# Two-layer attention and mixture-of-experts kernel: float16 parts for layer 1, one fused phase for its norm and preparation, folded head scale in the first attention

## The chip, the cores and the metric

One core of a Trainium2 chip runs the whole program in one launch. The metric is the device time of that launch in microseconds (us); lower is better. Engines are named as in the profile: PE (TensorE), DVE (VectorE), ACT (ScalarE), POOL (GpSimd), SP (SyncE, which only issues DMAs here). A "batch" or "row" is one of 8 sequences of 512 tokens with 128 features; as a tile it is 128 partitions x 512 float32.

## The reference, cut to what matters

```python
x = L0_attn_x                                  # [8, 512, 128]
xn = layernorm(x)
x = x + L0_attn(xn) + L0_ffn(xn)               # L0_ffn ends in a layer norm z (gain g2, bias be2) of y + moe(y)
xn = layernorm(x)
x = x + L1_attn(xn) + L1_ffn(xn)

# L0_attn: 16 heads; q and k are amplitude * (cos, sin) of a phase, 16 numbers a head
scores = (q_cos @ k_cos + q_sin @ k_sin) / sqrt(8) * exp(score_log_scale)[head]     # causal softmax, then @ v @ Wo.T
# L1_attn: q = xn @ Wq.T + bq, k = xn @ Wk.T + bk, v = xn @ Wv.T + bv, 8 numbers a head
scores = q @ k / sqrt(8)                       # causal softmax, then @ v @ Wo.T + bo
# L1_ffn: each token goes to its 2 best of 8 experts by the logits xn @ gate_w.T
```

## The kernel before, in words

The program is a list of phases that run one after the other: setup, mix0 (norm and the small attention of layer 0's feed-forward branch), route0, prepare0, experts0, attend0, norm1, route and prepare for layer 1, experts1, attend1. Every phase is one block with an instruction stream for each engine, written out by hand with semaphores, and all engines meet between phases. No scheduler orders anything: an engine does what its stream says in that order. `in_steps` (line 140) runs a step function for t = 0, 1, ...: the first steps written out, the middle ones in a hardware loop, the last ones written out. In step t each engine works on several units at once (t, t-1, t-2, ...), so the depth of the software pipeline stands in the code as `active(t, k, ...)`.

**attend** (line 1596) treats 32 units in each layer, each one batch and a group of 4 heads; four units make a row. In a unit PE computes all scores a first time (L1862, with a mask product L1874), DVE takes each query's maximum (L1986 to L1992) and splits it into two half-width parts (L2002, L2004), PE turns these (L1882), a DMA puts them into two more rows of q, and the second score product (L1894) then has the maximum already subtracted. ACT takes exp of it (L1820 in layer 1; in layer 0 L1825, whose scale is a column of `hscale` for each head, so five chunk pairs take 12 instructions a unit), POOL masks the diagonals (L1782), PE multiplies with v (L1907) and turns the result (L1915), DVE divides (L2018, L2022). At the end of a row the context is turned (L1921), copied by ACT (L1839), projected (L1927), and added by DVE into x_sum (L2035). Layer 0 does more: once a row, one unit later, it finishes layer 0's feed-forward branch. POOL adds y and the gathered expert rows, DVE takes statistics (L331 to L336), POOL raises them to -1/2 (L344), DVE normalises with four instructions (L350), POOL applies gain and bias (`second_gain`, L1757 and L1761), SP stores z. The unit with this work is called the z unit here.

**norm1** (line 808) loads z, adds x_sum, normalises on DVE (L350), keeps xn in `k.y` (ACT, L875) and the sum in x_sum (ACT, L873), turns xn (PE, L900) and computes the gate logits (L892). **route** (line 1248) turns the logits of all tokens into a destination row for each of the 2 x 32 tiles of token copies (`rank_row`). **prepare(…, 1)** (line 906) copies xn (ACT, L1069), turns it again (PE, L1105; ACT, L1062), projects v, q and k (L1118, L1135, L1136), and splits q and k into three bfloat16 parts each: q by L1220, k by ACT L1076, then five DVE passes L1181 to L1193 over 128x1024. v is kept by L1202. SP stores the parts in six slots of 8 rows a head (12 DMAs a batch, L970). Meanwhile POOL issues the 64 indirect DMAs of `scatter` (L804) that write each token copy, times its gate share, to its expert's rows. **experts1** begins with a load of these rows (L1438).

## Time and profile before

| what | value |
| --- | --- |
| median of 3 runs | 1462.8 us (1457.19 to 1467.2) |
| the profiled execution | 1460.39 us, span of its trace 1458.6 us |
| mean granted PE clock in it | 0.851 of full |
| busy share of the span | PE 71%, DVE 59%, ACT 49%, POOL 40% |
| attend0, from the trace | 451 to 790 us |
| norm1 | 790.6 to 828.1 us |
| route for layer 1 | 829.3 to 853 us |
| preparation for layer 1, with its scatter | 853.9 to 983.4 us |
| attend1 | 1163 us to the end |

The stretches of the table are read off the first and last instruction of each phase. Row starts and durations in the rows below are in us from the start of the span; a mean of one is in ns. A bracket at a row's end is the engine's idle time just before it and what ended it; "issue" means that nothing the profile shows was waited for, "remote" the same for an event that it could not place. A granted PE clock of 0.50 is 1.2 GHz and 1.00 is 2.4 GHz.

### The profile page before, as it was taken

The page shows a single profiled execution, that of the slowest core. Times are in us where ns is not written, and L with a number is a line of the kernel's source. Part 1 is how long each engine was busy: PE and PEld are TensorE (multiplying, and loading weights), DVE is VectorE, ACT ScalarE, POOL GpSimd, SP SyncE. Part 2 cuts the span into 40 slices and gives each one's busy share as a digit, 9 for nine tenths or more (in the row PEclk, how much of TensorE's full clock was granted, in tenths as well). Part 3 has the DMA queues.
Part 4 walks back from the last instruction along what each step waited for, and adds up shares of the span by engine and source line. Part 5 has one row for each costly group of instructions (what it writes and reads, how often), then busy time and mean ns, then how long its engine had stood idle before and what let it go on. Part 6 is the DMA issues. An engine that isn't in the chain of part 4 may idle for free. (4 is left out here: it accounts for less than half of the span.)

```text
span 1458.6 us, 27747 instructions
## 1 busy us (share of the span) xinstructions
PE 1034.1 (71%) x8910; PEld 662.4 (45%) x8910; DVE 867.5 (59%) x1745; ACT 711.1 (49%) x1302; POOL 583.4 (40%) x748
## 2 busy tenths in 40 slices
PE   3788365626895888787882642127999788888886
PEld 2455233305883444344441521016888644444443
DVE  1675348861225999788963761142333289888882
ACT  1455178861221877676781330002222247776774
POOL 3466268220001455454552267500000137666665
PEclk9999577767996999898996576578999969999999
DMA  5410014335662222222211024265666422222220
GB/s 163 145 38 23 29 54 125 120 123 173 185 190 72 70 58 69 58 60 61 67 33 47 22 72 130 69 190 160 193 194 187 138 67 78 72 70 75 68 66 26
DMA packets 170787, 140.03 MB, mean 96 GB/s; under 512 B 23952, under 2 KB 154560, under 8 KB 170688
## 3 DMA queue, kind: packets, MB, share of 16 engines
q1 hardware_dynamic: 162816, 125.67, 29.6%
q0 software_dynamic: 6144, 12.60, 2.8%
q8 instruction: 60, 0.98, 0.3%
q10 hardware_dynamic: 1728, 0.47, 0.1%
q14 instruction: 39, 0.32, 0.1%
HBM read 84.13 MB, written 51.90 MB: 93 GB/s over the span
## 5 line engine op out<-in xcount | busy, mean ns | idle before, releaser
L1894 PE MATMUL attend_attend_ps<-attend_q,attend_ks 50*128 50x512 f16 (+7 forms) x1024 | 246.6, 315 | 42.6 <-ACT attend_probs L1820 17.6
L1825 ACT ACTIVATE attend_probs<-attend_attend_ps,hscale 128x512 f32<-128x512 f32 (+1 forms) x384 | 214.0, 622 | 98.1 <-PE attend_attend_ps L1894 95.0
L1782 POOL TENSOR_SCALAR_AFFINE_SELECT attend_probs<-attend_probs 128x512 f32<-128x512 f32 x256 | 159.2, 636 | 205.8 <-ACT attend_probs L1825 118.4
L1820 ACT ACTIVATE attend_probs<-attend_attend_ps 128x512 f32<-128x512 f32 x320 | 176.8, 601 | 89.9 <-PE attend_attend_ps L1894 81.8
L1862 PE MATMUL attend_attend_ps<-attend_ks,attend_q 48*128 48x128 bf16 (+7 forms) x1024 | 196.5, 324 | 25.0 <-DMA attend_ks<-k_stack 17.4
L1907 PE MATMUL attend_attend_ps<-attend_probs,attend_vals 128*32 128x512 f32 (+3 forms) x2048 | 190.8, 472 | 0.0
L1989 DVE TENSOR_REDUCE attend_neg_max<-attend_attend_ps 128x2 f32<-128x1024 f32 x128 | 155.4, 1214 | 19.4 <-PE attend_attend_ps L1874 18.8
L1874 PE MATMUL attend_attend_ps<-identb,stairs 64*128 64x128 bf16 (+1 forms) x1280 | 147.1, 217 | 0.0
L1683 POOL MEMSET attend_ks<- 128x1024 f16 (+1 forms) x6 | 5.5, 955 | 352.1 <-POOLq L176 352.1
L1894 PEld LDWEIGHTS attend_attend_ps<-attend_q,attend_ks 50*128 50x128 f16 (+1 forms) x1024 | 71.1, 96 | 156.8 <-ACT attend_probs L1825 64.8
L1991 DVE TENSOR_REDUCE attend_neg_max<-attend_attend_ps 128x2 f32<-128x768 f32 x128 | 122.0, 953 | 30.0 <-PE attend_attend_ps L1874 28.6
L1874 PEld LDWEIGHTS attend_attend_ps<-identb,stairs 64*128 64x128 bf16 x1280 | 107.5, 102 | 19.8 <-issue 5.5
L1558 PE MATMUL experts_experts_ps<-experts_rowsT,experts_w_in 128*128 128x256 f32 (+1 forms) x468 | 109.8, 385 | 1.5 <-ACT experts_rowsT L1497 1.5
L1515 DVE TENSOR_TENSOR experts_hidden<-experts_experts_ps,experts_gate 128x512 f32<-128x512 f32 x39 | 27.0, 692 | 131.8 <-ACT experts_gate L1489 131.8
L1570 PE MATMUL experts_experts_ps<-experts_w_out,experts_hidden 128*128 128x128 f32 (+1 forms) x836 | 103.7, 275 | 1.5 <-DVE experts_result L1530 0.9
L1798 POOL DMA_INDIRECT attend_moe<-done,rank_row x96 | 93.4, 973 | 20.2 <-issue 20.2
L1570 PEld LDWEIGHTS experts_experts_ps<-experts_w_out,experts_hidden 128*128 128x128 f32 (+1 forms) x836 | 98.4, 191 | 2.0 <-issue 1.9
L1558 PEld LDWEIGHTS experts_experts_ps<-experts_rowsT,experts_w_in 128*128 128x128 f32 (+1 forms) x468 | 82.5, 183 | 16.4 <-ACT experts_rowsT L1497 2.1
L1862 PEld LDWEIGHTS attend_attend_ps<-attend_ks,attend_q 48*128 48x128 f16 (+1 forms) x1024 | 68.3, 98 | 40.3 <-DMA attend_ks<-k_stack 17.8
L1986 DVE TENSOR_REDUCE attend_neg_max<-attend_attend_ps 128x4 f32<-128x1024 f32 x64 | 78.3, 1223 | 12.9 <-PE attend_attend_ps L1874 12.7
L1489 ACT ACTIVATE experts_gate<-experts_experts_ps 128x512 f32<-128x512 f32 x39 | 23.3, 597 | 119.5 <-PE experts_experts_ps L1558 119.5
L1105 PE MATMUL prepare_prep_ps<-ident,prepare_xn 128*128 128x128 f32 x64 | 14.8, 374 | 92.6 <-DVE prepare_xn L350 50.2
(262 smaller groups left out, 1954.7 us busy)
## 6 DMA issues: line engine op xcount, KB each, us to landing
experts_w_in<-in_L_ffn_w_dram SPq DMA_DIRECT2D x78, 176.0 KB, 2.4
attend_q<-q_stack SPq DMA_DIRECT2D x128, 96.0 KB
attend_ks<-k_stack SPq DMA_DIRECT2D x128, 96.0 KB
experts_rows<-sorted SPq DMA_DIRECT2D x62, 128.0 KB, 2.1
done<-experts_result SPq DMA_DIRECT2D x62, 128.0 KB, 2.4
sorted<-mix_zeros SPq DMA_DIRECT2D x6, 1024.0 KB, 7.1
q_stack<-prepare_parts SPq DMA_DIRECT2D x24, 256.0 KB
k_stack<-prepare_parts SPq DMA_DIRECT2D x24, 256.0 KB
```

The lines of the kernel that those rows point to most:

```text
L1558: mm = pe.matmul(ps[0:size[c], hidden_bank(u, bank), half * ROWS:(half + 1) * ROWS], w_in[:, u.phase, w + c * P:w + c * P + size[c]], rows ...
L1570: mm = pe.matmul(ps[:, OUT, a * D:(a + 1) * D], hidden[0:size[c], u.par, c, a * P:(a + 1) * P], w_out[0:size[c], u.phase, c, :], start=(c ...
L1782: pool.affine_select(out=block_, in_=block_, compare_op=ALU.is_ge, fill=0.0, base=0, pattern=[[0, GH], [1, P]], channel_multiplier=-1).the ...
L1798: pool.indirect_dma_start(moe[:, c * NT + n, :], None, src, bass.IndirectOffsetOnAxis(ap=k.rank_row[:, c * NT + n:c * NT + n + 1], axis=0))\
L1820: act.activation(probs[:, u.par, 2 * c + side, :], ps[:, PROB + side, :], ACT.Exp).then_inc(exped.sem, 1)
L1825: ins = act.activation(probs[:, u.par, 2 * c + side, part], ps[:, PROB + side, part], ACT.Exp, scale=k.hscale[:, head:head + 1])
L1862: pe.matmul(ps[:, bank + side, col:col + (qt + 1) * P], q[rows(side, KR), g, pair, qt * P:(qt + 1) * P], ks[rows(side, KR), g, pair, 0:(qt ...
L1874: mm = pe.matmul(span[:, :, col:col + 64], k.stairs[here, stair:stair + P], k.identb[here, here].unsqueeze(1).broadcast_to([64, len(blocks ...
L1894: mm = pe.matmul(ps[:, PROB + side, col:col + S - kt * P], ks[rows(side, KM), g, pair, kt * P:(kt + 1) * P], q[rows(side, KM), g, pair, kt ...
L1907: mm = pe.matmul(ps[32 * h:32 * h + 32, MIX, kt * P:S], vals[:, u.par, kt * GH + h, :], probs[:, u.par, 2 * c + h % 2, col:col + S - kt * ...
L1989: ins = dve.tensor_reduce(out[:, :, c // 2, 3], pair_banks, X_AXIS, ALU.max, negate=True)
L1991: dve.tensor_reduce(out[:, :, c // 2, 2], pair_banks[:, :, 0:384], X_AXIS, ALU.max, negate=True)
```

## The change

Five edits, in the order of the program:

1. **setup**: the exp of the head scales on ACT goes. Half the log scale becomes a bias column `hscale` that prepare0 adds inside its exponent, on the q side and the k side alike. A new chain computes `balance`, a scale for each feature of layer 1's q and k that gives both the same size: DVE squares and sums the weight rows, POOL raises the two sums to powers (two instructions, at the end of POOL's list), DVE takes a reciprocal and three products.
2. **attend0**: the exp has one immediate scale (64^-2), so it is layer 1's code: 10 instructions of 128x512 a unit where there were 8 of 128x512 and 4 of 128x256. The z normalisation moves from four DVE instructions to one small DVE instruction (`z_shift`, 128x4) and four ACT instructions (Identity with scale and bias), one unit later. `second_gain` on POOL and the store of z follow a unit (and two steps) later.
3. **norm1** is fused with layer 1's preparation: one pass over the 8 batches, written out without a loop, turns xn once and computes q, k, logits and v from it. DVE's normalise and ACT's two copies are replaced by four ACT Identity instructions that write `k.y`. q and k become two float16 parts (ACT copies the high one, DVE subtracts the low one) in three slots of 8 rows a head: six stores a batch instead of twelve.
4. **route1** has the scatter behind it as a block of its own, in which POOL issues all 64 indirect DMAs and waits for them and every other engine waits at the block's end.
5. **attend1** reads 24 rows a head (plus two for the maximum) in float16 instead of 48 (plus two) in bfloat16.

```diff
@@ route
-def route_and_prepare1(nc, k):
-
+def route1(nc, k):
     with nc.sbuf_tensor("scaled", [P, 2, NT, D], F32) as k.scaled:
         route(nc, k, 1)
-        prepare(nc, k, 1)
+        with nc.Block() as block:
+            @block.gpsimd
+            def _(pool):
+                scatter(pool, k, 1, range(2 * NT))
+                for done in k.scattered[1]:
+                    pool.wait_ge(done.sem, 2 * NT // 4 * 16)
@@ attend, ACT
-                if layer == 1:
-                    act.activation(probs[:, u.par, 2 * c + side, :], ps[:, PROB + side, :], ACT.Exp).then_inc(exped.sem, 1)
-                    return
-                blocks = prob_chunk(c)
-                for pair, part in [(blocks[0][0], slice(0, S))] if c < 4 else [(0, slice(0, S // 2)), (1, slice(S // 2, S))]:
-                    head = u.group * GH + 2 * pair + side
-                    ins = act.activation(probs[:, u.par, 2 * c + side, part], ps[:, PROB + side, part], ACT.Exp,
-                                         scale=k.hscale[:, head:head + 1])
-                ins.then_inc(exped.sem, 1)
+                act.activation(probs[:, u.par, 2 * c + side, :], ps[:, PROB + side, :], ACT.Exp, scale=SCALE ** -2)\
+                   .then_inc(exped.sem, 1)
...
+                    if c == 1 and layer == 0 and active(t, 6, UNITS) and (t - 6).group == NG - 1:
+                        r = (t - 6).row
+                        act.wait_ge(z_shift_done.sem, z_shift_done.done(r))
+                        for j in range(QT):
+                            act.activation(z_norm[:, j, :], z_sum[:, j, :], ACT.Identity, bias=z_shift[:, j:j + 1],
+                                           scale=z_rstd[:, j:j + 1]).then_inc(z_normed.sem, 1)
@@ attend, DVE
-                        ln_apply(dve, z_norm, z_sum, z_mv, z_rstd, z_rstd_done, z_normed, (t - 5).row)
+                        r = (t - 5).row
+                        dve.wait_ge(z_rstd_done.sem, z_rstd_done.done(r))
+                        dve.scalar_tensor_tensor(out=z_shift[:, :], in0=z_mv[:, :, 0], scalar=-1.0, in1=z_rstd[:, :],
+                                                 op0=ALU.mult, op1=ALU.mult).then_inc(z_shift_done.sem, 1)
@@ attend, POOL
-                if layer == 0 and n >= 6 and (n - 6) % NG == 0:
-                    second_gain((n - 6) // NG)
+                if layer == 0 and n >= 7 and (n - 7) % NG == 0:
+                    second_gain((n - 7) // NG)
@@ norm1, DVE (new)
+            for t in steps:
                 if active(t, 1, B):
                     u = t - 1
+                    dve.wait_ge(rstd_done.sem, rstd_done.done(u))
...
+                    dve.scalar_tensor_tensor(out=shift[:, u.par, :], in0=mv[:, u.par, :, 0], scalar=-1.0, in1=rstd[:, u.par, :],
+                                             op0=ALU.mult, op1=ALU.mult).then_inc(shift_done.sem, 1)
+                if active(t, 0, B):
+                    x = k.x_sum[:, here(t), :]
                     dve.wait_ge(z_in[t.phase].sem, (t.turn + 1) * 16)
+                    dve.tensor_tensor(x, z_tile[:, t.phase, :, :], x, ALU.add).then_inc(summed.sem, 1)
@@ norm1, PE (new)
+                    pe.wait_ge(xn_done.sem, xn_done.done(u))
...
+                    for j in range(QT):
+                        mm = pe.transpose(ps[:, TURN + u.par, j * P:(j + 1) * P], k.y[:, u.n * QT + j, :], k.ident[:, :])
+                    mm.then_inc(turned.sem, 1)
                     pe.wait_ge(turned_ready.sem, turned_ready.done(u))
...
+                    pe.matmul(ps[:, QK + 2 * u.par, :], k.wT[:, W_Q1, :], xnT[:, u.par, :], start=True, stop=True)
+                    pe.matmul(ps[:, QK + 2 * u.par + 1, :], k.wT[:, W_K1, :], xnT[:, u.par, :], start=True, stop=True)\
+                      .then_inc(qk_proj.sem, 1)
```

In the fused phase a step of DVE, in full, is: `shift` of u = t-1, the sum of tile t, the low part of t-2, the statistics of t, then from PE's results q, logits and v of u. A step of ACT is: the four Identity instructions of u, the copy of xnT of u, the high part of t-2, then k of u. SP issues the load of z for tile t and then the six stores of t-2.

The first place is DVE in attend0's hardware loop, in the z unit. Before, `attend_z_stats` to `attend_z_mv` are the statistics, and `attend_z_norm` stands between the last maximum of one unit and the split of these maxima (`attend_max_parts`):

```order
L331 BN_STATS attend_z_stats<-attend_z_sum 128x6 x4
L336 BN_AGGR attend_z_mv<-attend_z_stats 128x2 x4
...
L1986 TENSOR_REDUCE attend_neg_max<-attend_attend_ps 128x4
L350 TENSOR_SCALAR attend_z_norm<-attend_z_sum,attend_z_mv,attend_z_rstd 128x128 x4
...
L2002 TENSOR_SCALAR attend_max_parts<-attend_neg_max 128x2x8
L2004 SCALAR_TENSOR_TENSOR attend_max_parts<-attend_neg_max,attend_max_parts 128x2x8
```

The same place on DVE after the change, with lines of the new code:

```order
L360 BN_STATS attend_z_stats<-attend_z_sum 128x6 x4
L365 BN_AGGR attend_z_mv<-attend_z_stats 128x2 x4
...
L2009 TENSOR_REDUCE attend_neg_max<-attend_attend_ps 128x4
L2080 SCALAR_TENSOR_TENSOR attend_z_shift<-attend_z_mv,attend_z_rstd 128x4
...
L2025 TENSOR_SCALAR attend_max_parts<-attend_neg_max 128x2x8
L2027 SCALAR_TENSOR_TENSOR attend_max_parts<-attend_neg_max,attend_max_parts 128x2x8
```

Four instructions of 128x128 became one of 128x4 at the same place; the statistics stay. The four went to ACT, between the exps of a unit (L1843), where nothing stood:

```order
L1843 ACTIVATE attend_probs<-attend_attend_ps 128x512
...
L1843 ACTIVATE attend_probs<-attend_attend_ps 128x512
L1861 ACTIVATE attend_z_norm<-attend_z_sum,attend_z_shift,attend_z_rstd 128x128 x4
...
L1843 ACTIVATE attend_probs<-attend_attend_ps 128x512
```

All later exps of that unit now stand behind them. The second place is DVE in a middle step of norm1. Before, a step holds the sum of a tile (L845), its statistics, the normalisation of the tile ahead and a copy of logits:

```order
L845 TENSOR_TENSOR norm_z_tile<-norm_z_tile,x_sum 128x512
L331 BN_STATS norm_stats<-norm_z_tile 128x6 x4
L334 COPY norm_stats<-norm_stats 128x1
L336 BN_AGGR norm_mv<-norm_stats 128x2 x4
L350 TENSOR_SCALAR norm_xn<-norm_z_tile,norm_mv,norm_rstd 128x128 x4
L857 COPY logits<-norm_ps 128x32
```

After the change a middle step on DVE is this; `norm_vals` is q, `norm_parts` the low parts of q and k:

```order
L895 SCALAR_TENSOR_TENSOR norm_shift<-norm_mv,norm_rstd 128x4
L900 TENSOR_TENSOR x_sum<-norm_z_tile,x_sum 128x512
L904 TENSOR_TENSOR norm_parts<-norm_vals,norm_parts 128x1024
L360 BN_STATS norm_stats<-x_sum 128x6 x4
L363 COPY norm_stats<-norm_stats 128x1
L365 BN_AGGR norm_mv<-norm_stats 128x2 x4
L913 TENSOR_SCALAR norm_vals<-norm_ps,col,balance 128x512
L916 COPY logits<-norm_ps 128x32
L919 TENSOR_TENSOR v_all<-norm_ps,row 128x512
```

`norm_shift` of the next tile, on which ACT's and then PE's work on that tile waits, stands behind `v_all` of this one.

## Rows read from the trace of the kernel before

**Rows 1.** Busy us by stretch: PE, PEld, DVE, ACT, POOL, PEclk, DMA, GB/s

```profile
451.00:790.00 339.00, 268.97 (x2944) 137.31 (x2944) 267.05 (x497) 228.42 (x424) 162.95 (x237) 0.87 0.20 58
1163.00:1458.60 295.60, 247.13 (x2944) 132.53 (x2944) 238.68 (x393) 193.61 (x361) 183.00 (x253) 0.94 0.23 66
```

**Rows 2.** Timeline of ACT (start, us): the copy that ends a unit of attend0

```profile
685.89 0.60 ACT L1845 COPY attend_mixT<-attend_attend_ps 128x512 f32<-128x512 f32 x1
...
697.95 0.60 ACT L1845 COPY attend_mixT<-attend_attend_ps 128x512 f32<-128x512 f32 x1
...
705.84 0.60 ACT L1845 COPY attend_mixT<-attend_attend_ps 128x512 f32<-128x512 f32 x1
```

**Rows 3.** Timeline of DVE around a z unit of attend0

```profile
601.70 0.86 DVE L331 BATCH_NORM_STATS2 attend_z_stats<-attend_z_sum 128x6 f32<-128x128 f32 x4
...
605.25 1.90 DVE L350 TENSOR_SCALAR attend_z_norm<-attend_z_sum,attend_z_mv,attend_z_rstd 128x128 f32<-128x128 f32 x4
...
607.27 1.27 DVE L2004 SCALAR_TENSOR_TENSOR attend_max_parts<-attend_neg_max,attend_max_parts 128x16 f16<-128x16 f32 x1
...
618.56 0.20 DVE L2004 SCALAR_TENSOR_TENSOR attend_max_parts<-attend_neg_max,attend_max_parts 128x16 f16<-128x16 f32 x1
```

**Rows 4.** Timeline of POOL in the same z unit

```profile
607.24 1.27 POOL L1757 TENSOR_TENSOR attend_z_gain<-attend_z_norm,row 128x512 f32<-128x512 f32 x1 [0.42 <-DVE attend_z_norm L350]
```

**Rows 5.** Timeline of PE in attend0: a z unit, and a loop's turn

```profile
594.25 0.60 PE L1894 MATMUL attend_attend_ps<-attend_q,attend_ks 50*128 50x512 f16 x1 [3.77 <-issue]
...
610.22 0.29 PE L1882 MATMUL attend_attend_ps<-identh,attend_max_parts 128*32 128x128 f16 x1 [2.47 <-DVE attend_context L2022]
```

**Rows 6.** Stretches of PE around idle time; PEclk stands third from the end

```profile
786.00:829.00 43.00, 22.76 (x96) 19.46 (x96) 25.02 (x120) 13.77 (x24) 10.07 (x16) 0.50 0.20 56
594.00:600.00 6.00, 5.75 (x34) 2.48 (x36) 3.07 (x5) 2.75 (x4) 0.09 (x1) 0.54 0.09 28
611.00:616.00 5.00, 5.00 (x51) 2.19 (x47) 3.06 (x6) 2.67 (x4) 1.90 (x4) 0.50 0.11 31
953.00:959.00 6.00, 3.25 (x16) 2.06 (x16) 4.32 (x6) 1.17 (x2) 0.00 (x0) 1.00 0.68 185
```

**Rows 7.** Longest waits from 854 to 943: us in total, times, longest

```profile
DVE v_all L1202 <- remote: 25.0, 2, 19.9
```

**Rows 8.** Timeline of POOL at norm1's start, and around route's end

```profile
797.45 1.02 POOL L344 TENSOR_TENSOR norm_rstd<-norm_var_eps,half 128x4 f32<-128x4 f32 x1
...
854.61 1.07 POOL L804 DMA_INDIRECT sorted<-scaled,rank_row  x1 [9.64 <-POOLq L176]
855.98 0.97 POOL L804 DMA_INDIRECT sorted<-scaled,rank_row  x1 [0.30 <-issue]
```

**Rows 9.** Timeline of SP at the preparation's end

```profile
979.55 3.82 SPq L970 DMA_DIRECT2D k_stack<-prepare_parts  x6
986.86 0.39 SPq L1438 DMA_DIRECT2D experts_rows<-sorted  x1
```

**Rows 10.** Timeline of DVE at norm1's end

```profile
827.95 0.19 DVE L857 COPY logits<-norm_ps 128x32 f32<-128x32 f32 x1 [3.31 <-PE norm_ps L892]
```

**Rows 11.** Timeline of DVE in attend1, where POOL adds the branches

```profile
1353.81 1.21 DVE L2004 SCALAR_TENSOR_TENSOR attend_max_parts<-attend_neg_max,attend_max_parts 128x16 bf16<-128x16 f32 x1
```

**Rows 12.** Timeline of ACT in mix0: four Identity instructions of 128x128

```profile
48.30 1.65 ACT L525 ACTIVATE mix_xn<-mix_x_tile,mix_shift_a,mix_rstd_a 128x128 f32<-128x128 f32 x4 [5.76 <-DVE mix_shift_a L747]
```

**Rows 13.** ACT's exps by shape in attend0: count, busy us, mean ns, idle

```profile
L1825 ACT ACTIVATE attend_probs<-attend_attend_ps,hscale 128x512 f32<-128x512 f32 x256 | 163.7, 694 | 89.2 <-PE attend_attend_ps L1894 86.1
```

**Rows 14.** Timeline of PE behind the scatter

```profile
949.86 1.16 PE L1118 MATMUL prepare_prep_ps<-wT,prepare_xnT 128*128 128x128 f32 x8 [0.81 <-ACT prepare_xnT L1062]
...
955.01 0.63 PE L1105 MATMUL prepare_prep_ps<-ident,prepare_xn 128*128 128x128 f32 x4 [2.05 <-DVE v_all L1202]
```

**Rows 15.** DVE's groups from 943 to 984

```profile
L1186 DVE TENSOR_TENSOR prepare_rest<-prepare_vals,prepare_parts 128x1024 f32<-128x1024 f32 x4 | 4.9, 1226 | 0.1
```

**Rows 16.** Timeline of POOL at the end of setup

```profile
14.55 0.31 POOL L465 MEMSET mix_zeros<- 128x256 f32 x1 [4.20 <-POOLq L176]
```

More of the change, by code:

```diff
@@ L839, in _ @@
+            for done in stacked:
+                sp.wait_ge(done.sem, done.done(B // 4 - 1))
         @block.vector
         def _(dve):
-            def step(t):
-                if active(t, 0, B):
-                    x_tile = z_tile[:, t.phase, :, :]
-                    dve.wait_ge(z_in[t.phase].sem, (t.turn + 1) * 16)
-                    dve.tensor_tensor(x_tile, x_tile, k.x_sum[:, here(t), :], ALU.add).then_inc(summed.sem, 1)
-                    ln_stats(dve, x_tile, stats, mv[:, t.par, :, :], stats_done, mv_done, t, summed)
+            for t in steps:
@@ L964, in store @@
             def store(u):
-                for side, which in enumerate((Q_PARTS[layer], K_PARTS[layer])):
+                for side, which in enumerate((Q_PARTS, K_PARTS)):
                     for slot in sorted(range(SLOTS), key=lambda s: which[s]):
-                        done = (high_done, mid_done, low_done)[which[slot]]
+                        done = (high_done, low_done)[which[slot]]
                         sp.wait_ge(done.sem, done.done(u))
@@ L996, in step @@
                     scatter(pool, k, 0, range(t.n * PER_STEP, min((t.n + 1) * PER_STEP, NT)))
[L998 to L1004 removed]
+            PER_STEP = -(-NT // FIRST)
+            in_steps(pool, B, DEPTH, step, 2, FIRST)
+            for done in k.scattered[0]:
+                pool.wait_ge(done.sem, NT // 4 * 16)
         @block.scalar
@@ L1604, in attend @@
     HP = GH // 2
+    KR = KRS[layer]
     KM = KR + 2
@@ L1688, in step @@
             def step(t):
+                if active(t, 3, UNITS):
+                    u = t - 3
+                    sp.wait_ge(maxT_ready.sem, maxT_ready.done(u))
+                    for side in range(2):
+                        sp.dma_start(q[64 * side + KR:64 * side + KM, u.group, :, :], maxT[16 * side:16 * side + 16, u.par, :])\
+                          .then_inc(max_in[u.par].sem, 16)
                 if active(t, 0, UNITS):
@@ L2111, in program @@
             phase(nc, k)
-PHASES = (setup, mix0, route0, prepare0, experts0, attend0, norm1, route_and_prepare1, experts1, attend1)
+PHASES = (setup, mix0, route0, prepare0, experts0, attend0, norm1, route1, experts1, attend1)
 _INS = ['L0_attn_x', 'L0_attn_Wq_amp', 'L0_attn_Wk_amp', 'L0_attn_Wq_phi', 'L0_attn_Wk_phi', 'L0_attn_Wv',
```

369 lines of the change are left out of this document (191 added, 178 removed).

## The prediction

> **What bounds the kernel now.** I read first the busy time by stretch, since the phases run one after the other. attend0 takes 339 us and attend1, which does the same 32 units, 295.6 [rows 1]; PE and DVE are each busy for some four fifths of either, so a unit is a round between these two, and what layer 0 adds is 43 us. The timeline says where: the copy that ends a unit comes 12.06 us after the one before it in a z unit and 7.89 us after it in the next unit [rows 2]. So a z unit costs 4.17 us more, once in each of seven rows. Next I read DVE in such a unit [rows 3]: the statistics (0.86 for the first four, some 1.25 in all), the normalisation 1.90, and then L2004, which takes 1.27 where it takes 0.20 in the next unit. POOL's gain runs from 607.24 to 608.51 [rows 4], just as long as L2004 is held. PE waited 2.47 us for its turn of the maxima in this time [rows 5], and from 611 to 616 its clock was at 0.50, 1.2 GHz [rows 6].
>
> norm1 runs at a granted clock of 0.50 throughout [rows 6]. In the preparation behind it the longest waits are not on an engine: DVE's v_all waits 25.0 us in two pieces for something that the trace can't place [rows 7], while POOL issues the scatter. The scatter starts at 854.61; 64 of its DMAs at 0.97 and a gap of 0.30 make 81 us [rows 8]. The preparation's last six stores are issued from 979.55 for 3.82 us, and experts1's first load follows 3.5 us later [rows 9]. So the preparation ended 48 us after the scatter would have ended undisturbed: the overlap hid little.
>
> **The change, part by part.** The profiled execution took 1460.4 us, of which 1458.6 is the span; the median of the runs is 2.4 us higher. The sum goes against 1460.4.
>
> *attend0.* In the z unit the normalisation's 1.90 becomes one instruction of 128x4, about as long as the logits copy's 0.19 [rows 10]: 1.7 less in the round. The statistics stay. POOL's gain no longer waits for DVE at the end of this unit, so L2004 is not held here: 1.07 less [rows 3]. That is 2.8; with a part of the slower clock that followed [rows 6], I take 3.2 of the 4.17. But the gain is still on POOL, one unit later and straight behind that unit's last mask, which is again where DVE splits maxima. In attend1, where POOL adds the branches at that point, L2004 takes 1.21 [rows 11]. So I put 1.0 back. ACT gets the four Identity instructions, 1.65 for four [rows 12], between the exps. It has slack there, 89 us of idle before 256 exps [rows 13], but PE takes exps in pairs and later ones stand behind; I put 0.3 back, bounded by 0 and 1.65. An exp of 128x512 falls from 0.694 [rows 13] to something near the 0.60 of a copy of that size [rows 2]; PE and DVE hide most of it, and I take 0.1 for each of the three other units. Together 3.2 - 1.0 - 0.3 + 0.3 = 2.2 a row, 15.4 in seven rows, 16 with the ends. Bounds: 5 if the delay moves to the next unit, 29 if all 4.17 go. SP issues the DMA of the maxima a step later in the code but in the same order among the loads, so I put nothing on it; a load that got ahead would delay PE's L1894 by its issue, some 0.4 as for experts1's load [rows 9].
>
> *The fused phase.* Its tiles are a round trip: DVE's shift of tile u stands behind v of u-1, ACT and PE wait for the shift, and v of u waits for PE. At full clock, by DVE's stream: shift 0.2, Identity 1.65 [rows 12], transposes 0.63 and ACT's copy 0.81 [rows 14], ACT's high part of the tile ahead 1.1 (an estimate: twice a copy's 0.60 [rows 2], less one start), low part 1.23 [rows 15], statistics 1.25, q 0.7 (an estimate from the same row, for half the size), logits 0.19, v 0.7: 8.5. PE works in it for 0.63, for 3.1 on v, q and k (949.86 to 952.96, where the idle time before 955.01 begins [rows 14]) and about 1 on logits, waits 0.8 for the copy, and sits idle for some 3.0 before the next transposes. Rows show what idle time does to the clock: behind 2.05 [rows 14] it stayed at 1.00, 953 to 959; behind 2.47 it was at 0.50, and behind 3.77 [rows 5] at 0.54 for 6 us [rows 6]. So 3.0 lies on the side where it had fallen. If it falls in each gap and is back after q and k, transposes take 1.1 and q and k 3.6 and the chain through PE is 0.2 + 1.65 + 1.1 + 0.65 + 3.6 + 1 + 1.1 + 0.7 = 10.0. If it never comes back, logits 1.9 and v 2.1 make it 11.8. I take 10.0. SP's load of a tile stands behind six stores, 3.82 [rows 9]; it makes the sum late by a few tenths at most, in time in which DVE waits for ACT's high part anyway.
>
> The first shift comes when rstd is done, at 798.5 [rows 8], the last 70 us later at 868.5; its tile needs some 8 to q and k, then high 1.1, low 1.2, the last stores with their landing 4.2 and the phase's end 1.1: route begins at 884. Before, it began 1.1 after norm1's last copy [rows 10], at 829.25, and the first scatter came 25.4 later [rows 8]. So now the scatter begins at 909.5, takes 81, and experts1's load follows 3.5 later [rows 9]: 994, where it was 986.86, a loss of 7. With a tile of 8.5 it is a gain of 4, with 11.8 a loss of 21. The scatter's pace has its own bounds: with nothing beside it, no row shows it faster than 0.97 and 0.30, and I see no reason for slower.
>
> The Trainium skill has a rule against this edit: its page "DMA: Bandwidth & Descriptors", in "Rules for kernel authors", asks to issue a DMA early, compute, and wait late. By it a bare scatter exposes 81 us that were hidden, and the sum would be 81 more than the one below, 1533. The trace differs: beside the scatter v_all waited 25.0 us in two pieces [rows 7], so that hiding was mostly not had; the rule's result gets none of the chances, and the sum above stands.
>
> *Setup.* POOL ends at 10.35 and the next phase begins at 14.55 [rows 16]. Two powers of 1.02 [rows 8] go behind POOL's list, then four small DVE instructions, some 1 us: the end comes 2 later, between 0 (if other work still ends last) and 3.
>
> *attend1.* Half the bytes of q and k, the same columns in the matmuls. The first loads land earlier: -1, between 0 and -4.
>
> The sum: -16 + 7 + 2 - 1 = -8, and 1460.4 - 8 = 1452.
>
> **Rivals.** First, the clock holds in the fused phase, because each gap ends just before it falls: a tile of 8.5, 11 less than forecast, 1441. For it: 2.05 did no harm. Against: 2.47 did [rows 5, 6].
>
> Second, attend0's loop turns get cheaper too. At a turn PE waited 3.77 for nothing that the trace shows [rows 5], and its clock was at 0.54 behind it [rows 6]; there are two such turns, and I estimate one at that wait and a third of a unit of 7.89 [rows 2], 6.4. If they go: 1452 - 13 = 1439. For it: ACT's list in the loop gets shorter. Against: PE's own hardly changes.
>
> Third, attend0's time only moves: L2004 held in the next unit [rows 11], ACT's four in PE's way, all but 5 us given back: 1460.4 - 5 + 7 + 2 - 1 = 1463.
>
> Fourth, on the other side, TensorE's clock decides: ACT's 1.65 in the middle of a unit, with the wait for exps behind it, gives PE the idle time there that it loses at the maxima, so attend0 gains nothing, and each gap of 3.0 in the fused phase leaves PE at 1.2 GHz for the whole tile, 11.8. Then 1460.4 + 0 + 21 + 2 - 1 = 1482. [...] For it: norm1 never left 0.50 [rows 6]. Against: a fused tile gives PE some three times norm1's work, and behind the scatter the same products ran at full clock [rows 6]. "TensorE: Matmul & The Clock Gate" in the Trainium skill ("HAM oscillation — how this bites in real kernels") describes such a kernel, whose clock falls in the wait of every tile; the trace agrees that it can after 2.47 [rows 5, 6], and shows that after 2.05 it need not [rows 14].
>
> **How the numbers follow.** A measurement here can tell about 1% from no change: under 1448.2 is faster, over 1477.4 slower. The forecast (1452, on its own 1445 to 1459) has 0.42, the first rival 0.17, the second 0.13, the third 0.15, the fourth 0.09, the rest 0.04. Faster: a quarter of the forecast, nearly all of the first two and half the rest, 0.41. Same: what is left of the forecast, the third and a little of the first two, 0.48. Slower: the fourth and half the rest, 0.11. The range leaves out the fourth and the lower part of the first two: 1432 to 1474.
>
> **What would show it.** attend0 shorter by some 16, its z unit near 9, L2004 still above 1 us once a row but a unit later: the first part is right. Tiles of the fused phase 10 us apart, transposes at 1.1 and v at 1.1: the second; all at full clock is the first rival. A scatter with a regular 1.27 and experts1's first load 7 later than before: the third. It is wrong if the scatter keeps another pace alone, if a z unit still takes 12, or if the stall at the loop's turn comes or goes.

## The result and the profile after

The changed kernel takes 1645.2 us (median of 10, 1642.5 to 1651.6) where the kernel before takes 1461.8 (median of 10): a ratio of 1.1255, 95% interval 1.1224 to 1.1286. It is 12.6% slower, and the forecast of 1452 with a range up to 1474 was wrong.

The first view is the page's slices of the span, forty of 41 us each, for PE's busy share and its granted clock. PE is busy for nine tenths or more nearly to the end, and the clock there is half.

```profile
PE   3887465368879888883650029998899999999997
...
PEclk9897677679969999995665559999555555555557
```

The second is the busy time by stretch, with the columns of [rows 1]: attend0, the fused phase, the scatter alone, the first 50 us of attend1 and the rest of it.

```profile
451.00:764.00 313.00, 249.80 (x2944) 132.88 (x2944) 255.06 (x473) 204.14 (x392) 163.09 (x237) 0.90 0.22 63
764.00:858.00 94.00, 56.48 (x192) 35.26 (x192) 39.18 (x120) 31.72 (x56) 9.68 (x16) 0.63 0.32 90
884.00:973.00 89.00, 0.00 (x0) 0.00 (x0) 0.00 (x0) 0.00 (x0) 61.60 (x64) 0.50 0.14 47
1150.00:1200.00 50.00, 41.25 (x271) 13.14 (x272) 32.14 (x48) 17.14 (x29) 16.02 (x23) 0.51 0.11 33
1200.00:1645.00 445.00, 435.52 (x2674) 152.44 (x2672) 222.26 (x346) 188.34 (x332) 167.30 (x230) 0.52 0.09 26
```

From 1200 us to the end PE is busy for 435.5 of 445 us, at a clock of 0.52, which is 1.2 GHz nearly throughout. Before, the same phase had 0.94 [rows 1]. From first score product to the end it takes 490.2 us where it took 290.7. Phase by phase, by the first instructions of each in the two profiled executions:

| stretch | before | after | difference | forecast |
| --- | --- | --- | --- | --- |
| up to attend0's first score product | 456.1 | 458.8 | +2.7 | +2 |
| attend0, to the first load of norm1 | 334.5 | 305.1 | -29.4 | -16 |
| norm, preparation, route, scatter, to experts1's first load | 196.3 | 208.7 | +12.5 | +7 |
| experts1, to attend1's first score product | 181.1 | 182.3 | +1.2 | 0 |
| attend1 | 290.7 | 490.2 | +199.6 | -1 |

So the changed kernel was 14 us ahead at experts1's first load (972.64 against 986.86 [rows 9]) and 13 at attend1's first score product, and lost 200 in the last phase. PE's groups there, by shape (count, busy us, mean ns, idle before):

```profile
L1917 PE MATMUL attend_attend_ps<-attend_q,attend_ks 26*128 26x512 f16 x116 | 67.7, 599 | 1.0 <-ACT attend_probs L1843 0.3
L1930 PE MATMUL attend_attend_ps<-attend_probs,attend_vals 128*32 128x512 f32 x240 | 57.2, 1046 | 0.0
...
L1885 PE MATMUL attend_attend_ps<-attend_ks,attend_q 24*128 24x512 f16 x108 | 47.2, 620 | 0.0
```

The shape 26*128 26x512 says what changed: 26 contraction rows and 512 columns. The count of instructions is the one of before (2944 in attend1 [rows 1]), idle time is almost none, and every kind shown is slow, L1930 too, which the change doesn't touch.

In attend0 the answer to [rows 2] is this, by the copy (L1868) that ends each unit, with the four Identity instructions that came to ACT:

```profile
556.26 0.59 ACT L1868 COPY attend_mixT<-attend_attend_ps 128x512 f32<-128x512 f32 x1
...
559.19 1.64 ACT L1861 ACTIVATE attend_z_norm<-attend_z_sum,attend_z_shift,attend_z_rstd 128x128 f32<-128x128 f32 x4
...
565.37 0.59 ACT L1868 COPY attend_mixT<-attend_attend_ps 128x512 f32<-128x512 f32 x1
...
573.58 0.59 ACT L1868 COPY attend_mixT<-attend_attend_ps 128x512 f32<-128x512 f32 x1
...
581.39 0.61 ACT L1868 COPY attend_mixT<-attend_attend_ps 128x512 f32<-128x512 f32 x1
```

The z unit takes 9.11 (12.06 before), the next 8.21 (7.89) and the one behind it 7.81. DVE shows what the prediction said of the two places, with [rows 3] for comparison:

```profile
557.59 0.41 DVE L2080 SCALAR_TENSOR_TENSOR attend_z_shift<-attend_z_mv,attend_z_rstd 128x4 f32<-128x4 f32 x1
...
558.64 0.55 DVE L2027 SCALAR_TENSOR_TENSOR attend_max_parts<-attend_neg_max,attend_max_parts 128x16 f16<-128x16 f32 x1
...
566.25 1.21 DVE L2027 SCALAR_TENSOR_TENSOR attend_max_parts<-attend_neg_max,attend_max_parts 128x16 f16<-128x16 f32 x1
```

The normalisation's 1.90 is an instruction of 0.41 now. L2027, the split that was held in the z unit (1.27), still takes 0.55 there, and is held a unit later instead (1.21). In the fused phase PE's tiles look like this:

```profile
800.21 1.14 PE L985 MATMUL norm_ps<-wT,norm_xnT 128*128 128x128 f32 x8
803.88 1.11 PE L967 MATMUL norm_ps<-ident,y_all 128*128 128x128 f32 x4 [2.53 <-ACT y_all L937]
805.67 2.08 PE L973 MATMUL norm_ps<-norm_xnT,wT 128*128 128x512 f32 x2 [0.68 <-ACT norm_xnT L942]
807.54 1.92 PE L974 MATMUL norm_ps<-norm_xnT,wT 128*128 128x512 f32 x2
809.24 1.21 PE L979 MATMUL norm_ps<-gateT,norm_xnT 128*128 128x8 f32 x8
810.31 1.14 PE L985 MATMUL norm_ps<-wT,norm_xnT 128*128 128x128 f32 x8
```

A tile takes 10.1 us (800.21 to 810.31, v to v). PE sits idle for 2.53 before the transposes, which then take 1.11; q and k take 3.8; v takes 1.14. These are the forecast's numbers for a clock that falls in each gap and comes back within the tile. The scatter alone ran at the forecast pace, 64 in 80.8 us, and experts1's load came 7.85 us after the last of them was issued:

```profile
884.00 1.07 POOL L833 DMA_INDIRECT sorted<-scaled,rank_row  x1 [9.54 <-PEq L1263]
...
963.83 0.96 POOL L833 DMA_INDIRECT sorted<-scaled,rank_row  x1 [0.30 <-issue]
```

SP's first load of experts1 is this row, which answers to the last of [rows 9]:

```profile
972.64 0.39 SPq L1461 DMA_DIRECT2D experts_rows<-sorted  x1
```

### The profile page after: what moved, and what is told of

It is laid out like the page before. It is cut to its first block and busy times, and to the rows that moved or that the text cites. A ratio compares the mean times of both kernels' runs of the same rounds, so it can differ in the third digit from the quotient of the medians.

```text
span 1645.2 us, 27390 instructions
## 1 busy us (share of the span) xinstructions
PE 1245.0 (76%) x8878; PEld 687.4 (42%) x8878; DVE 845.9 (51%) x1680; ACT 702.9 (43%) x1277; POOL 581.3 (35%) x750
## 5 line engine op out<-in xcount | busy, mean ns | idle before, releaser
L1843 ACT ACTIVATE attend_probs<-attend_attend_ps 128x512 f32<-128x512 f32 x640 | 363.8, 600 | 372.1 <-PE attend_attend_ps L1917 342.3
L1917 PE MATMUL attend_attend_ps<-attend_q,attend_ks 50*128 50x512 f16 (+7 forms) x1024 | 293.1, 379 | 17.8 <-ACT attend_probs L1843 9.6
L1885 PE MATMUL attend_attend_ps<-attend_ks,attend_q 48*128 48x512 f16 (+7 forms) x1024 | 247.1, 391 | 25.1 <-DMA attend_ks<-k_stack 17.1
L1930 PE MATMUL attend_attend_ps<-attend_probs,attend_vals 128*32 128x512 f32 (+3 forms) x2048 | 246.6, 591 | 0.0
L1564 PE MATMUL experts_experts_ps<-ident,experts_rows 128*128 128x128 f32 x124 | 25.5, 288 | 142.0 <-DMA experts_w_out<-in_L_ffn_w_dram 109.2
L1897 PE MATMUL attend_attend_ps<-identb,stairs 64*128 64x128 bf16 (+1 forms) x1280 | 128.7, 244 | 0.0
L1897 PEld LDWEIGHTS attend_attend_ps<-identb,stairs 64*128 64x128 bf16 x1280 | 74.2, 104 | 86.4 <-issue 80.1
L1885 PEld LDWEIGHTS attend_attend_ps<-attend_ks,attend_q 48*128 48x128 f16 (+1 forms) x1024 | 80.7, 109 | 57.4 <-issue 20.8
L1564 PEld LDWEIGHTS experts_experts_ps<-ident,experts_rows 128*128 128x128 f32 x124 | 16.2, 146 | 155.7 <-DMA experts_w_out<-in_L_ffn_w_dram 111.1
L1520 ACT COPY experts_rowsT<-experts_experts_ps 128x256 f32<-128x256 f32 x62 | 22.9, 370 | 127.4 <-PE experts_experts_ps L1564 127.2
```

The costliest lines, as they stand in the source:

```text
L1843: act.activation(probs[:, u.par, 2 * c + side, :], ps[:, PROB + side, :], ACT.Exp, scale=SCALE ** -2)\
L1885: pe.matmul(ps[:, bank + side, col:col + (qt + 1) * P], q[rows(side, KR), g, pair, qt * P:(qt + 1) * P], ks[rows(side, KR), g, pair, 0:(qt ...
L1897: mm = pe.matmul(span[:, :, col:col + 64], k.stairs[here, stair:stair + P], k.identb[here, here].unsqueeze(1).broadcast_to([64, len(blocks ...
L1917: mm = pe.matmul(ps[:, PROB + side, col:col + S - kt * P], ks[rows(side, KM), g, pair, kt * P:(kt + 1) * P], q[rows(side, KM), g, pair, kt ...
L1930: mm = pe.matmul(ps[32 * h:32 * h + 32, MIX, kt * P:S], vals[:, u.par, kt * GH + h, :], probs[:, u.par, 2 * c + h % 2, col:col + S - kt * ...
```

## The experiments

Three theories of the 200 us were set against each other. **Theory 1, rows**: with the score products over 24 and 26 contraction rows instead of 48 and 50, TensorE's clock stays at its lower level however busy it is. **Theory 2, start**: attend1 begins at 1.2 GHz, and a phase without slack never leaves it. **Theory 3, values**: the float16 parts of the balanced q and k are the cause. The kernels of these runs are the changed kernel with the edit shown.

**Padding to 48 and 50 rows.** The parts keep their 24 rows; zeros in q fill rows 24 to 47, and the maxima stand at 48 and 49.

```diff
-    KR = KRS[layer]
+    KL = KRS[layer]
+    KR = (KL, 48)[layer]
...
+            if layer == 1:
+                eng.memset(q[:, i, :, :], 0.0).then_inc(filled[i].sem, 1)
             eng.memset(ks[:, i, :, :], 1.0 / SHIFT).then_inc(filled[i].sem, 1)
...
-                            sp.dma_start(dst[rows(side, KR), t.group, :, :], src.rearrange("b h r t -> r (b h) t"))\
+                            sp.dma_start(dst[rows(side, KL), t.group, :, :], src.rearrange("b h r t -> r (b h) t"))\
```

> Theory 1 (contraction rows): attend1's score products run over 24 and 26 rows where before they ran over 48 and 50, and with so few rows TensorE stays at 1.2 GHz however busy it is. Here 24 rows of zeros (in q) stand between the parts and the maxima, so that the products run over 48 and 50 rows with the same results and the same loads. Expected: granted clock in attend1 0.9 or more, attend1 some 295 us instead of 490, the whole 1450 (1442 to 1460). Theory 2 (start): attend1 begins at 1.2 GHz and a phase in which TensorE has no slack stays there, whatever its rows: 0.50 and 1645. Theory 3 (values): the float16 parts of balanced q and k are the reason, not their count: 0.50 and 1645.

Measured: 1448.4 us (5 runs), 0.9902 of before, interval 0.987 to 0.9933. attend1 in the view by stretch, and two of PE's groups:

```profile
1148.00:1447.00 299.00, 249.09 (x2944) 133.02 (x2944) 239.26 (x394) 194.85 (x361) 185.91 (x256) 0.93 0.16 44
```

```profile
L1920 PE MATMUL attend_attend_ps<-attend_q,attend_ks 50*128 50x512 f16 x108 | 39.2, 384 | 7.2 <-ACT attend_probs L1846 7.2
...
L1933 PE MATMUL attend_attend_ps<-attend_probs,attend_vals 128*32 128x512 f32 x232 | 32.1, 626 | 0.0
```

The clock is 0.93, attend1 takes 294.8 us, and L1933, which is L1930 above, takes 0.63 instead of 1.05. Types, values, loads and order are those of the changed kernel. Theory 3 falls. The rows of zeros give back 197 us of the 200.

**40 and 42 rows, and 30 and 32.** The same edit with another number for 48.

```diff
-    KR = (KL, 48)[layer]
+    KR = (KL, 40)[layer]
```

and 30 in the other.

> The same with 40 and 42 rows. Theory 1, if the clock goes by blocks of 32 rows in use: as with 48 and 50, 1450. Theory 1, if it goes by the number of rows: between, the clock at 0.50 for a part of attend1, 1480 to 1620. Theories 2 and 3: 1645.

> The same with 30 and 32 rows: padding of the same kind, but inside one block of 32 rows. Theory 1 by blocks of 32: 0.50 and 1645, as without padding. Theory 1 by number: little better than 1645. Theories 2 and 3: 1645. If this one is fast, it is the zeros or the extra fill at the start of attend1, not the rows.

Measured: 1453.4 and 1643.5 us (one execution each). attend1 with 40 and 42 rows, then with 30 and 32:

```profile
1150.00:1452.00 302.00, 251.95 (x2944) 134.47 (x2944) 238.84 (x393) 193.67 (x361) 184.61 (x255) 0.92 0.15 43
```

```profile
1150.00:1642.00 492.00, 477.90 (x2944) 165.99 (x2942) 253.44 (x392) 204.14 (x360) 180.46 (x251) 0.51 0.09 26
```

Padding and the extra fill do nothing by themselves: 30 and 32 rows stay at 0.51, 40 and 42 run at 0.92. None of the row counts tried gave a time between; between 32 and 40 none was tried.

**attend0 with 24 and 26 rows.** If rows decide, the first attention must fall as the second did. The edit leaves out the sine half of layer 0's scores.

```diff
-    KR = KRS[layer]
+    KR = 24
...
-                            src = stacks[which][bass.ds(t.row, 1), t.group * GH + side:(t.group + 1) * GH:2, :, :]
+                            src = stacks[which][bass.ds(t.row, 1), t.group * GH + side:(t.group + 1) * GH:2, 0:KR, :]
```

> The changed kernel with attend0's score products over 24 and 26 rows too: it leaves out the sine half of layer 0's scores. attend0 otherwise begins and runs as in the changed kernel, where its clock was 0.9 to 1.00. Theory 1: attend0 falls to 0.50 and takes some 490 us instead of 305, the whole 1830. Theories 2 and 3: attend0 keeps 0.9 or more, the whole 1645.

Measured: 1839.6 us (one execution), 194 more than the changed kernel.

```profile
451.00:951.00 500.00, 477.44 (x2944) 166.89 (x2944) 270.58 (x473) 216.10 (x392) 160.15 (x235) 0.52 0.09 27
```

attend0, which had 0.90, is at 0.52. Its entry is the changed kernel's, and its numbers are layer 0's own, without the sine half. Theories 2 and 3 have no place for that.

**Only the first product over 24 rows.** The padded kernel, in which the product for the maxima reads 24 rows again and the second one 50.

```diff
-                        pe.matmul(ps[:, bank + side, col:col + (qt + 1) * P], q[rows(side, KR), g, pair, qt * P:(qt + 1) * P],
-                                  ks[rows(side, KR), g, pair, 0:(qt + 1) * P], start=(n == 0), stop=False)
+                        pe.matmul(ps[:, bank + side, col:col + (qt + 1) * P], q[rows(side, KL), g, pair, qt * P:(qt + 1) * P],
+                                  ks[rows(side, KL), g, pair, 0:(qt + 1) * P], start=(n == 0), stop=False)
```

> The padded kernel, but the first score product (the one for the maxima) again over 24 rows; the second over 50. Theory 1 by blocks of 32 rows in use: one of the two products, about half of the score columns, is back in one block. If both products have to be in two blocks, 0.50 and 1645; if one is enough, 0.9 and 1450; a clock that changes to and fro between, 1480 to 1600.

Measured: 1644.4 us (one execution), attend1 at 0.52.

```profile
1150.00:1642.00 492.00, 475.73 (x2944) 155.31 (x2944) 251.59 (x393) 204.17 (x360) 184.79 (x255) 0.52 0.10 27
```

Few rows in the first product alone, which stands next to the mask products of 64 rows, are enough to lose all. Few rows in the second alone were not tried.

**48 rows for the first eight units only.** The last kernel, with the first product over 48 rows in the written-out units and over 24 in the loop.

```diff
+                KF = KR if layer == 0 or isinstance(u.turn, int) else KL
...
-                        pe.matmul(ps[:, bank + side, col:col + (qt + 1) * P], q[rows(side, KL), g, pair, qt * P:(qt + 1) * P],
-                                  ks[rows(side, KL), g, pair, 0:(qt + 1) * P], start=(n == 0), stop=False)
+                        pe.matmul(ps[:, bank + side, col:col + (qt + 1) * P], q[rows(side, KF), g, pair, qt * P:(qt + 1) * P],
+                                  ks[rows(side, KF), g, pair, 0:(qt + 1) * P], start=(n == 0), stop=False)
```

> The kernel with the first product over 24 and the second over 50 rows (which stayed at 0.50), but with 48 rows in the first product too for the first 8 of attend1's 32 units. The phase then reaches 2.4 GHz in these units, as the padded kernel does, and goes on with 24 rows. If what TensorE does at the time decides, the clock falls to 0.50 at the ninth unit and the rest takes 15 us a unit: 24 x 7 more than 1448, some 1610. If only the way out of the low clock needs the rows, it stays at 0.9 and 1450.

Measured: 1604.0 us (one execution). The stretches of attend1 around the ninth unit:

```profile
1190.00:1210.00 20.00, 17.43 (x229) 9.03 (x225) 18.04 (x30) 13.67 (x27) 13.45 (x18) 1.00 0.13 35
1210.00:1230.00 20.00, 19.54 (x174) 7.26 (x166) 14.84 (x25) 12.40 (x23) 10.56 (x16) 0.85 0.20 56
1230.00:1250.00 20.00, 20.00 (x136) 6.22 (x132) 9.60 (x15) 8.37 (x15) 5.88 (x9) 0.50 0.06 18
1250.00:1602.00 352.00, 343.09 (x2097) 113.68 (x2095) 171.47 (x271) 148.62 (x263) 133.84 (x183) 0.52 0.09 26
```

The clock had come up to 1.00 and fell again after the loop began (its first product over 24 rows stands at 1213.37), with PE busy for 19.5 of 20 us while it fell. So the clock is not a matter of how the phase began: what TensorE does at the time decides. Theory 2 falls with this as well, and theory 1 stands for these phases.

**The scatter alone, in the kernel before.** The kernel before, with the scatter of layer 1 in a block of its own between route and preparation.

```diff
         route(nc, k, 1)
+        with nc.Block() as block:
+            @block.gpsimd
+            def _(pool):
+                scatter(pool, k, 1, range(2 * NT))
+                for done in k.scattered[1]:
+                    pool.wait_ge(done.sem, 2 * NT // 4 * 16)
         prepare(nc, k, 1)
```

> The kernel before with one edit: the scatter of layer 1 in a block of its own between route and preparation, nothing else beside it. My reading: beside the scatter the preparation mostly stood still, so little is lost. The preparation alone would take its 12 stores a batch of 7.7 us, 8 x 7.7 + 10 = 72, the scatter 81 + 2, together 155 where they took 129.5: 1463 + 25 = 1488. If the overlap hid all that a scatter takes: 1463 + 81 = 1544. If it hid nothing: 1463.

Measured: 1493.3 us against 1458.9, 1.0227 of before, interval 1.0174 to 1.0281: 34 us more.

```profile
859.00 1.07 POOL L804 DMA_INDIRECT sorted<-scaled,rank_row  x1 [9.56 <-PEq L1240]
```

```profile
1019.91 3.85 SPq L970 DMA_DIRECT2D k_stack<-prepare_parts  x6
1027.24 0.39 SPq L1442 DMA_DIRECT2D experts_rows<-sorted  x1
```

From the first scatter to experts1's load it takes 168 us where it took 132 [rows 8, 9]. The preparation by itself took 77, from ACT's first copy at 946.65 to the issue of the last stores, where 72 were expected. The overlap hid 34 of the scatter's 81 us: not "little", but under half of the 81 that the prediction worked out from the rule on overlap in the Trainium skill ("DMA: Bandwidth & Descriptors", "Rules for kernel authors"). The rule itself gives no such amount: it asks to issue early and wait late, and names the fixed setup cost as what overlaps. Why the preparation stood still beside the scatter was not tried.

**What attend0's edits are worth.** The padded kernel, with the z normalisation back on DVE and the gain and the store of z a unit earlier, so that of what PE, DVE, ACT and POOL do there only the folded head scale is left. SP's new order stays too: its DMA of the maxima stands behind the store of z of a step, where it stood ahead of it.

```diff
-                        r = (t - 5).row
-                        dve.wait_ge(z_rstd_done.sem, z_rstd_done.done(r))
-                        dve.scalar_tensor_tensor(out=z_shift[:, :], in0=z_mv[:, :, 0], scalar=-1.0, in1=z_rstd[:, :],
-                                                 op0=ALU.mult, op1=ALU.mult).then_inc(z_shift_done.sem, 1)
+                        ln_apply(dve, z_norm, z_sum, z_mv, z_rstd, z_rstd_done, z_normed, (t - 5).row)
...
-                if layer == 0 and n >= 7 and (n - 7) % NG == 0:
+                if layer == 0 and n >= 6 and (n - 6) % NG == 0:
```

> The padded kernel with the z normalisation back on DVE (and the gain and the store a unit earlier again), so that of attend0's edits only the folded head scale is left. attend0 is 29 us shorter than before. If the moved normalisation makes most of it, as forecast (3.2 less 1.3 a row of the z unit against 0.3 of the exps), 1448 + 15 to 20 = 1463 to 1468. If the folded scale makes most of it: under 1458.

Measured: 1462.7 us, 0.9992 of before, interval 0.9965 to 1.0018; 14.3 more than the padded kernel. attend0's first score product and norm1's first load:

```profile
458.70 0.61 PE L1882 MATMUL attend_attend_ps<-attend_ks,attend_q 48*128 48x512 f16 x2 [9.18 <-DMA attend_ks<-k_stack]
```

```profile
778.99 1.52 SPq L871 DMA_DIRECT2D norm_z_tile<-z  x3
```

From the one to the other are 320.3 us: 14.2 less than before with the folded scale (and SP's order, which was not tried by itself), and 15.2 less again with the normalisation moved. The granted clock in attend0 is 0.87 before and 0.87 here (451 to 779 us); it is 0.90 only with the normalisation moved.

**The round trip of the fused phase.** The padded kernel, with DVE's shift of the next tile ahead of `v_all` of this one.

```diff
                if active(t, 1, B):
                    u = t - 1
-                    dve.wait_ge(rstd_done.sem, rstd_done.done(u))
...
-                    dve.scalar_tensor_tensor(out=shift[:, u.par, :], in0=mv[:, u.par, :, 0], scalar=-1.0, in1=rstd[:, u.par, :],
-                                             op0=ALU.mult, op1=ALU.mult).then_inc(shift_done.sem, 1)
...
+                if active(t, 0, B):
+                    dve.wait_ge(rstd_done.sem, rstd_done.done(t))
...
+                    dve.scalar_tensor_tensor(out=shift[:, t.par, :], in0=mv[:, t.par, :, 0], scalar=-1.0, in1=rstd[:, t.par, :],
+                                             op0=ALU.mult, op1=ALU.mult).then_inc(shift_done.sem, 1)
...
                     dve.wait_ge(v_proj.sem, v_proj.done(u))
```

> The padded kernel (48 and 50 rows in attend1) with one instruction of the fused phase moved: DVE's shift of the next tile stands ahead of v_all of this one, not behind it. If a tile of the fused phase is a round trip through that place, as forecast, the next tile's Identity instructions run beside PE's v, PE's gap falls from 2.5 us to about 1, its clock stays up, and a tile takes some 8 us instead of 10.1: 7 x 2.1 = 15 less, 1433. If SP's six stores and load or ACT's stream set the tile, 10 stays and 1448.

Measured: 1436.0 us, 0.9838 of before, interval 0.9786 to 0.989, which overlaps the padded kernel's 0.987 to 0.9933. By the medians it is 12 less than the padded kernel, by the two ratios 9, of 15 expected.

```profile
789.30 1.12 PE L968 MATMUL norm_ps<-ident,y_all 128*128 128x128 f32 x4 [3.01 <-ACT y_all L938]
...
798.41 1.11 PE L968 MATMUL norm_ps<-ident,y_all 128*128 128x128 f32 x4
800.20 2.08 PE L974 MATMUL norm_ps<-norm_xnT,wT 128*128 128x512 f32 x2 [0.68 <-ACT norm_xnT L943]
...
805.34 2.06 PE L986 MATMUL norm_ps<-wT,norm_xnT 128*128 128x128 f32 x8
807.52 1.12 PE L968 MATMUL norm_ps<-ident,y_all 128*128 128x128 f32 x4
```

A tile takes 9.1 us (798.41 to 807.52) or 8.6. In the tiles that begin at 780.74, 798.41, 807.52 and 825.07 PE's gap is down to the copy's 0.68, so the shift's place was part of the round trip, as the forecast said. In the tiles at 789.30 and 833.62, each behind one that PE did at the higher clock, it still waits 3.0 for ACT, and 1.3 in the tile at 816.08. And without the gap the transposes at 798.41 take 1.11 and v 2.06: the clock is low through that whole tile, 0.50 from 790 to 810 us. The gap wasn't all that held it there.

**Best version.** The same, and POOL's gain of z behind the first mask of a unit.

```diff
                         mask(n, i)
+                        if i == 0 and layer == 0 and n >= 8 and n % NG == 0:
+                            second_gain(n // NG - 2)
-                if layer == 0 and n >= 7 and (n - 7) % NG == 0:
+                if layer == 0 and n in (UNITS - 1, UNITS + NG - 1):
                     second_gain((n - 7) // NG)
```

> The padded kernel with the early shift (1436), and POOL's gain of z behind the first mask of a unit, where DVE only reads maxima from PSUM, not behind the last. If POOL's instruction holds DVE's split of the maxima by 1.0 a row, that goes: 7 less, 1429. If the masks behind the gain are late for PE instead: 1436 or more.

Measured: 1431.0 us, 0.9775 of before, interval 0.9724 to 0.9826; the interval overlaps that of the last kernel, whose median is 5 higher. The split of the maxima over attend0, in the changed kernel and in this one:

```profile
L2027 DVE SCALAR_TENSOR_TENSOR attend_max_parts<-attend_neg_max,attend_max_parts 128x16 f16<-128x16 f32 x32 | 17.8, 555 | 1.1
```

```profile
L2033 DVE SCALAR_TENSOR_TENSOR attend_max_parts<-attend_neg_max,attend_max_parts 128x16 f16<-128x16 f32 x32 | 11.7, 366 | 1.1
```

17.8 us became 11.7 for 32 splits: the hold of 1.0 a row is mostly gone. This is the lowest median of all kernels here.

## Why the prediction was wrong

**attend1, the step that failed.** The prediction says "Half the bytes of q and k, the same columns in the matmuls. The first loads land earlier: -1, between 0 and -4." It measured +199.6. The step took a matmul's time to go by its columns alone, so that halving the contraction rows could only save loads. The runs showed two things in its place. With 24 and 26 rows the clock was 0.52, and with 40 and more rows 0.92 to 0.94, in the same phase, with the same results. And at one and the same clock the products don't follow each other alike. These are TensorE's weight loads (PEld) for a pair of score products over 512 columns and for the mask products behind it, in the changed kernel, with 48 rows in attend0 and with 24 in attend1, the clock at 0.50 in both:

```profile
458.82 0.10 PEld L1885 LDWEIGHTS attend_attend_ps<-attend_ks,attend_q 48*128 48x128 f16 x2 [9.71 <-DMA attend_ks<-k_stack]
458.84 0.12 PEld L1897 LDWEIGHTS attend_attend_ps<-identb,stairs 64*128 64x128 bf16 x2
...
1154.98 0.10 PEld L1885 LDWEIGHTS attend_attend_ps<-attend_ks,attend_q 24*128 24x128 f16 x2 [7.77 <-DMA attend_ks<-k_stack]
1155.52 0.13 PEld L1897 LDWEIGHTS attend_attend_ps<-identb,stairs 64*128 64x128 bf16 x4 [0.44 <-issue]
```

A pair itself takes 0.61 either way. But behind 48 rows the masks' weights load 0.02 after the pair's, and behind 24 rows 0.54 after them, when the pair is nearly done; the next pair starts 0.77 instead of 0.52 after the first. The kernel with 48 rows for eight units shows that the low clock is not what makes this wait, for it is there at the ninth unit, while the clock is still 1.00 (1210 to 1223 us):

```profile
1213.37 0.09 PEld L1889 LDWEIGHTS attend_attend_ps<-attend_ks,attend_q 24*128 24x128 f16 x2 [0.23 <-DVE attend_neg_max L2013]
1213.69 0.11 PEld L1901 LDWEIGHTS attend_attend_ps<-identb,stairs 64*128 64x128 bf16 x4 [0.23 <-issue]
```

PE's busy time doesn't show this wait, for the pair's own 0.61 covers it. Whether the wait is what keeps the clock low, and how the 200 us divide between the two, no run separates. Few rows alone don't bring the clock down: in mix0 of the kernel before, the score products of the small attention (L587) have 32 rows, and the clock is 1.00.

```profile
81.00:135.00 54.00, 46.24 (x491) 31.59 (x490) 40.11 (x131) 30.04 (x64) 34.70 (x39) 1.00 0.08 27
```

```profile
L587 PE MATMUL mix_mix_ps<-mix_kT,mix_qT 32*128 32x128 f32 x128 | 4.7, 283 | 0.0
```

They come in runs of 32 there and are 4.7 of PE's 46.2 us. So the trace before held no sign of the loss: both its attentions had 48 and 50 rows, and the phase with 32 rows ran at the higher clock in this stretch. The price could have been bounded, though: both levels of the clock stood in [rows 6], and the prediction applied the lower one only to idle gaps.

The fourth rival had the right mechanism in kind, TensorE's clock, and the right side. It put it in the wrong place: in gaps of attend0 and of the fused phase, not in a phase with no gap at all. That it named the right side is luck. "TensorE: Matmul & The Clock Gate" in the Trainium skill ("What's actually happening") says that throttling is the default and that the clock follows how busy the engine has been. By the profile's busy time the trace differs: busy for 435.5 of 445 us, the engine was at 0.52 all the same. But that busy time holds the waits between products, so no run here shows whether it is the busy that the page means.

**attend0, right in place, too small.** -29.4 against -16, the upper bound being 29. The z unit came to 9.11, as said, and the held split moved a unit later, as said (1.21). The move of the normalisation gave 15.2, near the forecast's 1.9 a row, some 13. What was mis-sized is the folded head scale: 0.1 a unit in three units, 2 in all, where it gave 14.2, with SP's new order, on which the prediction put nothing. ACT had 89 us of idle time before its exps [rows 13], and the step took that as cover for PE's part of the round too. In the code PE's second product of a chunk waits for the exp of the chunk before it in the same bank, so that idle time of ACT and the exps may be two halves of one round; that reading is argued, the 14.2 are measured. The wait at the loop's turn shrank but stayed, 2.7 us where [rows 5] had 3.77, so the second rival didn't come:

```profile
584.56 0.60 PE L1917 MATMUL attend_attend_ps<-attend_q,attend_ks 50*128 50x512 f16 x1 [2.74 <-issue]
```

**The fused phase, right in its tile.** +12.5 against +7. A tile took 10.1 where 10.0 was forecast, with transposes of 1.11 and v of 1.14, and the clock fell in each gap of 2.53. That was in part luck, for the prediction told from the length of a gap whether the clock falls, and the trace before doesn't bear this out: behind a gap of 2.57 (it ends at 532.46) the clock was 1.00 up to 538 us, and behind one of 2.16 (it ends at 768.82) it was 0.67 over the next 5.2 us. Most of the rest of the difference stands behind the scatter: 7.85 us from its last issue to experts1's load, where the prediction took the 3.5 of [rows 9] from the end of its 81 us; the landing and two ends of a block come on top. The first tile was also longer, 11.5 (its shift at 770.76, the next at 782.29). The first rival, a clock that holds, didn't come.

**"The overlap hid little"** was wrong in size: 34 us. It didn't enter the sum, which went by the new phases' own length.

**Setup** was forecast at +2. It is 2.0: POOL's first instruction of the next phase, which answers to [rows 16], stands at 16.55.

```profile
16.55 0.31 POOL L494 MEMSET mix_zeros<- 128x256 f32 x1 [1.52 <-POOLq L176]
```

With the clock kept, the padded kernel's 1448.4 lies 3.6 under the 1452. That is luck in part: attend0 saved 13 more than forecast and the fused phase lost 5 more.

## What to carry to other kernels

Before cutting the contraction rows of a matmul that fills a phase, look at the granted clock of that phase after the change and at how soon the next product's weights load, and not only at its columns: here rows of zeros, which cost no load, were worth 197 us. When a phase is busy throughout and every kind of its instructions is slow, those that nobody changed too, read the clock first. And the idle time of an engine in front of its instructions need not be cover for them: ten exps of 0.60 in place of twelve instructions, eight of them 0.69 [rows 13], gave 14.2 us (with SP's new order) in a phase where that engine had stood idle 89.

## What was not expected of the hardware

With both score products over 40 rows or more TensorE ran at 0.92 to 0.94 in attend1; with 30 and 32, with 24 and 26, and with 24 in the first of the two alone, at 0.51 or 0.52 for the whole phase, busy over 95% of it by the profile. It goes both ways within a phase (1.00, then 0.50 from the ninth unit on). Rows of zeros serve as well as data. What goes with the few rows is the wait of the mask product's weights, 0.54 instead of 0.02 at the lower clock and 0.32 at the higher. Whether that wait holds the clock down stays open: no run gave all products of a unit the same few rows, took the masks away, padded with other numbers than zeros, or tried few rows in bfloat16. In the fused phase, too, the clock stayed low through whole tiles with a gap of 0.68 (798.41 to 807.52 in the kernel with the early shift), and the cause of that stays open.
